# Turns and scaled sine of the second pair made on TensorE, relu split over two engines

## The edit

For pair 1 only, ACT makes a copy of the transposed x2 scaled by 0.1/2pi, and TensorE multiplies it with W1 on top of theta, which `phases` has put into the same banks. DVE then rounds and subtracts straight from PSUM. The hidden product itself goes to four other banks, and a matmul with a diagonal matrix of coefficients (`s_diag`, made once by POOL) adds coefficient times sine there. Relu of groups 0 and 2 is on DVE, of 1 and 3 on ACT. The order of the last steps is changed too.

```diff
-    S.2.5 normalise.0 T.0 M.3.12 copy_z.0 PV.2.2 M.3.13 Z.0
+    S.2.5 normalise.0 T.0 M.3.12 copy_z.0 scales PV.2.2 M.3.13 Z.0
...
-    S.3.11 PV.3.8 normalise.1 sine_table.0 PV.3.9 PV.3.10 PV.3.11 sine.0 copy_z.1 biases.0 T.1 bias_y.1 ones.3 z.0 Z.1 Y.1
-    fill.6 project.0 turn_x2.1 stats.3 apply.3 stats.4 hidden.1 relu.0 warm.1 copy_x2.1 warm.2 warm.3 warm.4 apply.4 warm.5
-    turns.1 warm.6 sine.1 warm.7 z.1 biases.1 project.1 warm.8 warm.9 warm.10 stats.5 warm.11 warm.12 apply.5 warm.13 warm.14
-    warm.15 relu.1
+    S.3.11 PV.3.8 normalise.1 sine_table.0 PV.3.9 PV.3.10 PV.3.11 sine.0 copy_z.1 biases.0 T.1 bias_y.1 ones.3 z.0 Z.1
+    phases.0 Y.1 fill.6 relu.0 stats.3 apply.3 phases.1 warm.2 turn_x2.1 copy_x2.1 project.0 hidden.1 warm.3 biases.1 turns.1
+    sine.1 stats.4 sines.1 relu.1 apply.4 project.1 warm.4 warm.5 stats.5 apply.5 warm.1 warm.6 warm.7 warm.8 warm.9 warm.10
+    warm.11 warm.12 warm.13 warm.14 warm.15
...
-        H_BANK, F_BANK = ((4, 4), (0, 3)), (5, 2)
+        H_BANK, TURN_BANK, F_BANK = ((4, 4, 4, 4), (1, 4, 6, 0)), (0, 3), (5, 2)
...
+                    if kind == "scales":
+                        nc.gpsimd.tensor_tensor(s_diag[:, :, :], ident.rearrange("p (o n) -> p o n", o=1).to_broadcast([P, G, P]),
+                                                s_coef[:, :].rearrange("p (g o) -> p g o", o=1).to_broadcast([P, G, P]), ALU.mult
+                                                ).then_inc(scales_set, 1)
...
+                        if at[0] == PAIRS - 1:
+                            nc.scalar.activation(x2T_turns[:, :], ring_bank(("turn_x2", at[0]))[:, 0:P], ACT.Copy, scale=0.1 * INV2PI
+                                                 ).then_inc(x2T_scaled, 1)
                         nc.scalar.copy(x2T[:, at[0], :], ring_bank(("turn_x2", at[0]))[:, 0:P]).then_inc(x2T_sb, 1)
-                    if kind == "turns" and at[0] == PAIRS - 1:
-                        for g in range(G // 2, G):
-                            nc.scalar.activation(turn[:, p, cut], banks[H_BANK[p][1]][:, cut], ACT.Identity, scale=0.1 * INV2PI,
-                                                 bias=theta_turns[:, g:g + 1]).then_inc(turn_by_act, 1)
...
+                    if kind == "phases":
+                        for g in (2 * h, 2 * h + 1):
+                            nc.tensor.matmul(banks[TURN_BANK[h]][:, g * P:(g + 1) * P], ident,
+                                             theta_turns[:, g:g + 1].to_broadcast([P, P]), start=(g % 2 == 0),
+                                             stop=False, skip_group_check=True)
...
+                    if kind == "hidden" and at[0] == PAIRS - 1:
+                        pe.wait_ge(x2T_scaled, 1)
+                        for h in range(2):
+                            for g in (2 * h, 2 * h + 1):
+                                last = nc.tensor.matmul(banks[TURN_BANK[h]][:, g * P:(g + 1) * P], w("W1")[:, g * P:(g + 1) * P],
+                                                        x2T_turns[:, :], start=False, stop=True, skip_group_check=True)
+                            last.then_inc(turns_ps, 1)
+                        for g in range(G):
+                            nc.tensor.matmul(banks[H_BANK[p][g]][:, g * P:(g + 1) * P], w("W1")[:, g * P:(g + 1) * P],
+                                             x2T[:, p, :], start=True, stop=False)
+                    if kind == "sines":
+                        for h in range(2):
+                            pe.wait_ge(sine_ready, 2 * p + h + 1)
+                            for g in (2 * h, 2 * h + 1):
+                                last = nc.tensor.matmul(banks[H_BANK[p][g]][:, cut], s_diag[:, g, :], sine[:, p, cut],
+                                                        start=False, stop=True)
+                                last.then_inc(sines_ps, 1)
...
+                                dve.wait_ge(turns_ps, h + 1)
+                                turned = banks[TURN_BANK[h]][:, cut]
+                            dve.tensor_scalar(whole[:, p, cut], turned, ROUND, -ROUND, ALU.add, ALU.add).then_inc(whole_ready, 1)
                             dve.wait_ge(whole_ready, 2 * p + h + 1)
+                            dve.tensor_tensor(turn[:, p, cut], turned, whole[:, p, cut], ALU.subtract).then_inc(frac_ready, 1)
+                    if kind == "relu" and at[0] == PAIRS - 1:
+                        for g in range(0, G, 2):
+                            dve.wait_ge(sines_ps, g + 1)
+                            dve.tensor_scalar(hid[p][:, cut], banks[H_BANK[p][g]][:, cut], w("b1")[:, g:g + 1], 0.0,
+                                              ALU.add, ALU.max).then_inc(hid_by_dve, 1)
```

More of the change, by code:

```diff
@@ L270, in build @@
         s_coef, theta_turns = sb("s_coef", [P, G]), sb("theta_turns", [P, G])
-        x2T = sb("x2T", [P, PAIRS, P])
+        x2T, x2T_turns = sb("x2T", [P, PAIRS, P]), sb("x2T_turns", [P, P])
+        s_diag = sb("s_diag", [P, G, P])
         turn, whole, sine, z = (c_hl[b][:, :, :].rearrange("p k s -> p (k s)").bitcast(F32)[:, 0:PAIRS * FF].rearrange(
@@ L345, in build @@
             sem("h_ps"), sem("turn_ready"), sem("whole_ready"), sem("frac_ready"), sem("sine_ready"))
-        turn_by_act = sem("turn_by_act")
+        x2T_scaled, turns_ps, scales_set, angles_set, sines_ps, hid_by_dve = (
+            sem("x2T_scaled"), sem("turns_ps"), sem("scales_set"), sem("angles_set"), sem("sines_ps"), sem("hid_by_dve"))
         z_ready, hid_ready, f_ps, stored = sem("z_ready"), sem("hid_ready"), sem("f_ps"), sem("stored")
@@ L452, in _ @@
                             nc.gpsimd.tensor_tensor(to, q, mask, ALU.mult).then_inc(qmax_done[b], 1)
+                    if kind == "scales":
+                        pool.wait_ge(angles_set, 2)
+                        pool.wait_ge(packed["b"], 16)
+                        nc.gpsimd.tensor_tensor(s_diag[:, :, :], ident.rearrange("p (o n) -> p o n", o=1).to_broadcast([P, G, P]),
+                                                s_coef[:, :].rearrange("p (g o) -> p g o", o=1).to_broadcast([P, G, P]), ALU.mult
+                                                ).then_inc(scales_set, 1)
                     if kind == "diag":
@@ L543, in _ @@
                         act.wait_ge(made["turn_x2"], n + 1)
+                        if at[0] == PAIRS - 1:
+                            nc.scalar.activation(x2T_turns[:, :], ring_bank(("turn_x2", at[0]))[:, 0:P], ACT.Copy, scale=0.1 * INV2PI
+                                                 ).then_inc(x2T_scaled, 1)
                         nc.scalar.copy(x2T[:, at[0], :], ring_bank(("turn_x2", at[0]))[:, 0:P]).then_inc(x2T_sb, 1)
-                    if kind == "turns" and at[0] == PAIRS - 1:
-                        p = at[0]
-                        act.wait_ge(h_ps, 2 * p + 2)
-                        for g in range(G // 2, G):
-                            cut = slice(g * P, (g + 1) * P)
-                            nc.scalar.activation(turn[:, p, cut], banks[H_BANK[p][1]][:, cut], ACT.Identity, scale=0.1 * INV2PI,
-                                                 bias=theta_turns[:, g:g + 1]).then_inc(turn_by_act, 1)
                     if kind == "sine":
@@ L561, in _ @@
                         for g in range(G):
-                            act.wait_ge(z_ready, p * G + g + 1)
-                            nc.scalar.activation(hid[p][:, g * P:(g + 1) * P], z[:, p, g * P:(g + 1) * P], ACT.Relu,
-                                                 bias=w("b1")[:, g:g + 1]).then_inc(hid_ready, 1)
+                            cut = slice(g * P, (g + 1) * P)
+                            if p < PAIRS - 1:
+                                act.wait_ge(z_ready, g + 1)
+                                nc.scalar.activation(hid[p][:, cut], z[:, p, cut], ACT.Relu, bias=w("b1")[:, g:g + 1]
+                                                     ).then_inc(hid_ready, 1)
+                            elif g % 2:
+                                act.wait_ge(sines_ps, g + 1)
+                                nc.scalar.activation(hid[p][:, cut], banks[H_BANK[p][g]][:, cut], ACT.Relu,
+                                                     bias=w("b1")[:, g:g + 1]).then_inc(hid_ready, 1)
             @block.tensor
@@ L587, in _ @@
                     if kind == "bias_y":
-                        pe.wait_ge(p_ready, B * KT)
+                        pe.wait_ge(p_ready, B * KT - 1)
                         bias_y(banks[BANK_OF["Y", at[0]]], at[0])
@@ L832, in _ @@
                             nc.tensor.matmul(banks[F_BANK[p]][:, 0:D], ident, after_ln[:, PAIRS + p, :], start=False, stop=False)
-                    if kind == "hidden":
+                    if kind == "phases":
+                        h = at[0]
+                        pe.wait_ge(p_ready, B * KT - 1 + h)
+                        pe.wait_ge(angles_set, 1)
+                        for g in (2 * h, 2 * h + 1):
+                            nc.tensor.matmul(banks[TURN_BANK[h]][:, g * P:(g + 1) * P], ident,
```

(80 more changed lines are left out.)

## The program it belongs to

```python
def _quantum_transform(hidden, theta, w_real, w_imag):
    imag = w_imag * jnp.sin(theta + hidden * 0.1)
    quantum_phase = jnp.cos(theta) * w_real + jnp.sin(theta) * w_imag
    return hidden + quantum_phase * imag * 0.1
hidden = jnp.einsum('bsd,df->bsf', x, W1) + b1          # d = 128, f = 512
q = _quantum_transform(hidden, quantum_phases, quantum_weights_real, quantum_weights_imag)
act = jax.nn.relu(q)
return jnp.einsum('bsf,fd->bsd', act, W2) + b2
...
x = _layernorm(x + _L0_ffn_ref(x, ...), axis=-1)
```

## Baseline

| | before |
|---|---|
| time, median of 3 runs | 117.93 us (117.42 to 118.05) |
| the profiled execution: time / span of its slowest core | 117.55 us / 115.8 us |
| spans of the 8 cores | 114.8 to 115.8 us |
| granted TensorE clock, all cores | 1.000 |
| busy: PE (matmul) / DVE / ACT / POOL | 95% / 77% / 70% / 43% |

### Its profile

How to read it: one execution, slowest core, us unless ns; L and a number is a source line. 1 busy time by engine, 2 the same in 40 slices (tenths; PEclk the granted TensorE clock), 3 DMA queues, 4 the chain that set the end, 5 groups by cost and what they waited for, 6 DMA issues and landing times.

```text
span 115.8 us, 4141 instructions; the slowest of 8 cores (114.8 to 115.8 us)
## 1 busy us (share of the span) xinstructions
PE 109.5 (95%) x1693; PEld 76.2 (66%) x1693; DVE 89.0 (77%) x212; ACT 81.5 (70%) x132; POOL 49.4 (43%) x70
## 2 busy tenths in 40 slices
PE   6999999799999998988999999999999899998894
PEld 4786498474557676453588666667577586775782
DVE  3235879889999999999998999999998316047852
ACT  4148545777458799996874989798767899974450
POOL 8910267849859999899960000000007000001101
PEclk9999999999999999999999999999999999999999
DMA  3899930071830660027284000000000000000001
GB/s 109 176 288 300 317 125 3 0 263 37 285 83 0 208 195 6 0 78 251 79 268 132 6 6 0 0 6 6 0 6 3 6 0 6 6 3 0 23 0 28
DMA packets 3813, 9.57 MB, mean 83 GB/s; under 512 B 593, under 2 KB 1489, under 8 KB 3794
## 3 DMA queue, kind: packets, MB, share of 16 engines
q1 hardware_dynamic: 3794, 9.30, 26.7%
HBM read 4.56 MB, written 0.13 MB: 41 GB/s over the span
## 4 chain that ended last, share of the span: by engine, by line
issue 41%; PE 41%; POOL 11%; DVE 4%; ACT 1%; POOLq 0%
PE psum L612 6%; PE psum L726 4%; PE psum L755 4%; POOL k_hl L435 3%; PE psum L744 3%; DVE mx L977 3%; PE psum L740 2%; PE psum L720 2%; POOL q_max L452 2%; PE psum L626 2%; PE psum L712 2%; PE psum L643 2%; POOL q_diag L457 2%; PE psum L701 2%; PE psum L650 2%
## 5 line engine op out<-in xcount | busy, mean ns | idle before, releaser
L977 DVE TENSOR_REDUCE mx<-psum 128x1 f32<-128x500 f32 x84 | 51.5, 669 | 1.3 <-PE psum L755 0.9
L526 ACT ACTIVATE shared<-psum 125x896 f32<-125x896 f32 x48 | 41.2, 919 | 5.4 <-PE psum L784 5.1
L755 PE MATMUL psum<-k_hl,q_max 64*128 64x500 f16 (+1 forms) x84 | 23.6, 379 | 1.6 <-issue 0.8
L421 POOL TENSOR_TENSOR rstd<-mv,minus_half 128x1 f32<-128x1 f32 x6 | 3.3, 553 | 49.9 <-DVE mv L875 49.8
L801 PE MATMUL psum<-shared,v_ext 125*32 125x112 f32 x576 | 18.8, 263 | 0.1
L784 PE MATMUL psum<-q_diag,k_stack 64*128 64x112 f16 x384 | 17.9, 211 | 0.5 <-ACT q_diag L520 0.2
L435 POOL TENSOR_TENSOR k_hl<-k,k_hl 128x500 f16<-128x500 f32 x12 | 13.8, 1160 | 8.0 <-ACT k L507 8.0
L801 PEld LDWEIGHTS psum<-shared,v_ext 125*32 125x32 f32 x576 | 13.4, 109 | 4.0 <-issue 2.9
L784 PEld LDWEIGHTS psum<-q_diag,k_stack 64*128 64x128 f16 x384 | 12.1, 94 | 5.7 <-issue 2.1
L755 PEld LDWEIGHTS psum<-k_hl,q_max 64*128 64x128 f16 (+1 forms) x84 | 6.5, 93 | 10.5 <-DVE mx L977 4.3
L500 ACT ACTIVATE k_hl<-psum,weights_b 128x500 f16<-128x500 f32 x12 | 8.2, 679 | 5.6 <-PE psum L726 4.1
(11 more groups left out here) (157 smaller groups left out, 170.6 us busy)
## 6 DMA issues: line engine op xcount, KB each, us to landing
k_stack<-k_hl SPq DMA_DIRECT2D x24, 187.5 KB, 3.2
c_in<-ctx SPq DMA_DIRECT2D x2, 750.0 KB, 7.1
c_in<-ctx SPq DMA_DIRECT2D x3, 250.0 KB, 6.5
c_hl<-ctx SPq DMA_DIRECT2D x1, 750.0 KB, 10.7
weights_d<-pack_d SPq DMA_DIRECT2D x1, 576.5 KB, 11.2
weights_a<-pack_a SPq DMA_DIRECT2D x1, 328.0 KB, 3.0
weights_c<-pack_c SPq DMA_DIRECT2D x1, 270.0 KB, 6.8
weights_b<-pack_b SPq DMA_DIRECT2D x1, 192.5 KB, 5.6
```

The lines of the kernel that those rows point to most:

```text
L526: nc.scalar.activation(probs[0:KP, n % PBUF, :].rearrange("p (h c) -> p h c", h=2), psum[0:KP, pair:pair + 2, 0:HQ // 2], ACT.Exp, scale=SCALE
L755: nc.tensor.matmul(bank[:, 0:CH], q_max[b][part, first:first + P], k_hl[b][part, 0, c * CH:(c + 1) * CH], start=True, stop=True).then_inc( ...
L977: dve.tensor_reduce(mx[:, b, r * KC + c:r * KC + c + 1], ring_bank(step)[:, 0:CH], AX.X, ALU.max).then_inc(mx_done, 1)
```

## Forecast, written ahead of the run

The prediction took pair 1's final chain as the bound: a gain of 0.5 to 0.7 us, eaten by the later hidden product and statistics moved onto the chain, leaving plus 0.2 to 0.3 us: 118.2 us, range 117.4 to 118.8.

## On the chip

Change in run time: +0.36%.

| | before | after |
|---|---|---|
| time, median of 16 runs each on shared chips | 117.72 us (117.28 to 118.16) | 118.17 us (117.94 to 118.23) |
| ratio | | 1.0036, 95% interval 1.0022 to 1.0049 |
| the profiled execution: span of its slowest core | 115.8 us | 116.4 us |
| granted TensorE clock, all cores | 1.000 | 1.000 |
| tail: start of the statistics of norm 3 to start of those of norm 5 | 7.04 us | 7.70 us |

A forecast was written before the change was run, and what follows sets the result against it.

The forecast's parts named there:

- The scaled product makes the second fraction (the argument of the second sine) ready some 0.3 us sooner: Pair 1's turns on DVE: rounding directly from PSUM at 0.42 to 0.46 us, each half about 0.8 us, fraction 0.3 us sooner.
- The projection of pair 0 ahead of the hidden product delays it by 0.5 us and DVE by 0.5: TensorE before pair 1's hidden product: 1.16 us of projection starts near 107.0, product near 108.0, DVE held until 108.75.
- The statistics of norm 4 hold DVE until 111.25, and the relus come behind them: DVE after its four steps end near 110.35: 0.91 us of statistics, then two relus of about 0.35 each until 111.9.
- the way to 118.8 us: Strongest way to slower: PSUM rounding nearer 0.5 us, biases ahead of sine products delaying both relus; slower by over 0.5%: 0.26.
- Two relus on each engine save 0.3 us over z and four relus: After pair 1's last sine: two relus per engine replace z and four relus, saving about 0.3 us.
- The sum: statistics of norm 5 0.2 to 0.3 us later, 118.2 us in all: Kernel's end: last two projections need 0.6 us more, so the last statistics start near 112.5 instead of 112.28; 118.2 us.

## Afterwards

### Why the prediction was right in its time and wrong in its path

The main cause of the measured outcome: at the end of the kernel TensorE became the chain. The change gives it two more products of pair 1, and the new order puts the projection of pair 0 there too, so from 107.10 to 112.89 us its matmuls stand nearly end to end for 5.79 us, where the kernel before had 1.63 us of harmless filler in that stretch. One filler matmul and the two that add b2 and x2 (1.15 us together) stood ahead of the sine products, which waited from 109.81 until 110.89 although their first sine was ready. Taking that one filler matmul of 0.32 us out made the tail (from the start of the statistics of norm 3 to the start of those of norm 5, 7.04 us before and 7.70 us after) 0.32 us shorter; taking the matmuls for b2 and x2 out as well gave 0.45 us together. With all the work of the change kept, three filler matmuls left out, the projection of pair 0 ahead of the transpose and the matmuls for b2 and x2 in the wait for the copy, the tail was 0.52 us shorter.

- *The scaled product makes the second fraction (the argument of the second sine) ready some 0.3 us sooner.* Right in kind, sized too high. DVE needs 1.67 us for rounding and subtracting both halves, instead of 1.88 with the forming of the first turns, which is 0.21, and 0.19 us showed when the projection of pair 0 was put back ahead of the transpose. Rounding 128 x 256 takes 0.42 us from PSUM, where the kernel before took 0.28 to 0.29 us for it from SBUF. The Trainium skill, page "VectorE: DVE Perf Modes", section "Why PSUM operands drop a tier", says that float32 operands from PSUM run at the base rate; its section "The perf-mode tier table (the rule you actually need)" gives this operation twice that rate from SBUF. The trace agrees in direction, though 0.42 is less than twice 0.29.
- *The projection of pair 0 ahead of the hidden product delays it by 0.5 us and DVE by 0.5.* Right in kind, sized too high: the product started 0.37 us late (107.83 for 107.46) and DVE 0.26 us late (108.47 for 108.21). The projection runs under the copy of x2T, and its eight instructions take 0.89 us in the stream, not 1.16. Put back ahead of the transpose, it shortened the tail by 0.25 us (7.70 to 7.45).
- *The statistics of norm 4 hold DVE until 111.25, and the relus come behind them.* This is the step that failed. They ended at 110.97, and DVE then waited 0.35 us for TensorE. What it waited for was the queue: the filler and the matmuls for b2 and x2 (the biases) ahead of the sine products. The prediction had named the biases, but as the way to 118.8 us and not as the likely course. It had added up DVE and left out TensorE's own sum. What it said of DVE is the next limit: once TensorE's queue was cleared by the two moves and the fillers left out, the last step of these statistics held DVE's first relu until 110.47 in that trace, though its sine product was done at 110.00, and the last product began right behind that relu; that accounts for 0.13 of the last 0.14 us over the tail of before. It is read from the trace, as no run moved the statistics alone.
- *Two relus on each engine save 0.3 us over z and four relus.* Not so. With TensorE's queue cleared in that way, the last relu ended 1.17 us after the second sine, against 1.16 us before: the sine products and relus took as long as z and relu, and nothing was saved. With the sine part alone undone, the last product ended 1.71 us after the second sine, as before (1.70).
- *The sum: statistics of norm 5 0.2 to 0.3 us later, 118.2 us in all.* The time came out at 118.17 us, 0.45 us over the 117.72 of before. The tail itself grew by 0.66 us, two to three times the sum. That the forecast came so close is luck: its starting number, 117.93 us, was 0.21 us above the later median of 117.72, and the time grew by less than the tail, for a reason that no run settled.

### What to carry to other kernels

When work is moved to an engine that looks idle, add up that engine's whole queue between the two waits, filler and side work included, and compare it with the stretch it has to fit into. A filler matmul is free only while its engine has nothing to do; once the engine is the chain, it costs up to its full length (0.32 us of 0.32), and taking more out helps only until the next engine sets the end (0.13 us for 0.83). Moving side work behind the urgent work doesn't help if the next urgent work on the same engine stands behind it: here that made the tail 0.51 us longer, while putting it into the wait for the copy, with the projection ahead of the transpose and three filler matmuls left out, took off 0.52 us.

### What the runs showed of the hardware that was not expected

Four float32 products of 128 x 128 by 128 took 0.89 us when their operands had been ready for some time, and 1.16 us when the first had to wait for its operand (the scaled product: 0.89 us behind the projection, 1.16 us behind the copy). So a group that starts from a stop pays some 0.27 us once that a full queue hides behind the work ahead of it: its first instruction shows 0.38 us, where in the stream one follows the other every 0.11 us. When the two pairs of sine products each started from a stop, a pair took 0.68 and 0.71 us, 1.39 us for the four, against 0.89 us in the full queue. That goes with the sine products winning nothing over z even when the queue was cleared: the last relu came 1.17 us after the second sine, against 1.16 us before.
